# Order of the gathers of experts 0 and 2, and the place where expert 0's y is weighed

## What was changed

Behind expert 1, the rows of expert 2 are gathered second and those of expert 0 third. The three multiplications that weigh the y of expert 0 move on VectorE from behind `h_low(1, 1)`, ahead of `hidden(1, 3)`, to behind `hidden(1, 5)`. The place of the weighings of the other experts, the slots and all instructions stay the same.

```diff
@@ -1267,7 +1267,7 @@
                 w_low(e + 1, 0)
                 hidden(e, 2)
                 h_low(e, 1)
-                if e < E - 1:
+                if 1 < e < E - 1:
                     weigh_transposed(e - 1)
                 if e == 1:
                     count_extras()
@@ -1278,6 +1278,8 @@
                 h_low(e, 3)
                 w_low(e + 1, 2)
                 hidden(e, 5)
+                if e == 1:
+                    weigh_transposed(0)
                 h_low(e, 4)
                 w_low(e + 1, 3)
                 h_low(e, 5)
@@ -1415,7 +1417,7 @@
 
             pool.wait_ge(gather_listed, 1)
             pool.wait_ge(rows_stored, 16 * NG)
-            for e in (1, 0, 2):
+            for e in (1, 2, 0):
                 gather(e)
             pool.wait_ge(lists_ready, 2)
             pool.wait_ge(x2_stored, 16 * (NG - 1))
```

## What the kernel has to compute

```python
def _L0_ffn_ref(x, router_w, gate_w, up_w, down_w):     # E = 8 experts, F = 688, K = 2 per row
    xf = x.reshape(-1, h)                                # 1024 rows of 256
    logits = xf @ router_w.T
    top_v, top_i = jax.lax.top_k(logits, K)
    probs = jax.nn.softmax(top_v.astype(jnp.float32), axis=-1).astype(logits.dtype)
    combine = jnp.sum(jax.nn.one_hot(top_i, E, dtype=x.dtype) * probs[..., None], axis=1)
    g = jnp.einsum('th,efh->etf', xf, gate_w)
    u = jnp.einsum('th,efh->etf', xf, up_w)
    y = jnp.einsum('etf,ehf->eth', jax.nn.silu(g) * u, down_w)
    out = jnp.einsum('te,eth->th', combine, y)
...
x = x + _L0_xattn_ref(ctx_512, _layernorm(x, axis=-1), ...)
x = x + _L0_ffn_ref(_layernorm(x, axis=-1), ...)
```

## The kernel as it stood

| What | Value |
|---|---|
| Time, median of 3 runs | 196.85 us (196.35 to 198.28) |
| Time of the profiled execution | 195.71 us |
| Span of the profiled execution | 194.0 us |
| TensorE (PE) busy | 165.8 us, 85% |
| VectorE (DVE) busy | 146.7 us, 76% |
| ScalarE (ACT) busy | 114.8 us, 59% |
| GpSimd (POOL) busy | 88.7 us, 46% |
| Mean granted clock | 0.924 |

### One profiled run, no edit

How to read it: one execution, slowest core, us unless ns; L and a number is a source line. 1 busy time by engine, 2 the same in 40 slices (tenths; PEclk the granted TensorE clock), 3 DMA queues, 4 the chain that set the end, 5 groups by cost and what they waited for, 6 DMA issues and landing times.

```text
span 194.0 us, 3347 instructions
## 1 busy us (share of the span) xinstructions
PE 165.8 (85%) x1132; PEld 153.2 (79%) x1132; DVE 146.7 (76%) x425; ACT 114.8 (59%) x245; POOL 88.7 (46%) x97
## 2 busy tenths in 40 slices
PE   6930359999889999968999999999999999999930
PEld 5830125499888998966999999999999999999920
DVE  5599999888896869869489679679769859865410
ACT  2075999917963654846477477577577587554100
POOL 8250050016500059856827817826836835436260
PEclk9995557999859999999999999999999999999995
DMA  4899200079433011595496397398398222305040
GB/s 84 292 377 367 68 0 0 0 205 332 140 110 115 2 28 35 145 313 150 92 368 118 37 329 207 40 300 231 34 307 241 25 63 22 34 2 58 0 54 0
DMA packets 18498, 25.81 MB, mean 133 GB/s; under 512 B 6832, under 2 KB 12464, under 8 KB 18480
## 3 DMA queue, kind: packets, MB, share of 16 engines
q1 hardware_dynamic: 14464, 20.38, 31.0%
q0 software_dynamic: 3856, 5.06, 16.2%
q10 hardware_dynamic: 160, 0.15, 0.4%
HBM read 21.35 MB, written 4.49 MB: 133 GB/s over the span
## 4 chain that ended last, share of the span: by engine, by line
PE 67%; POOL 8%; DVE 8%; DMA 5%; ACT 5%; issue 4%; ACTq 0%; POOLq 0%; DVEq 0%
PE ps L605 15%; PE ps L570 10%; PE ps L564 10%; PE ps L565 10%; POOL xg L1401 6%; PE ps L447 4%; DMA xg<-xn_rows,gather_ids 3%; PE ps L515 2%; PE ps L616 2%; PE ps L556 2%; POOL out L1411 2%; PE ps L462 2%; PE ps L465 2%; PE ps L485 2%; PE ps L398 1%
## 5 line engine op out<-in xcount | busy, mean ns | idle before, releaser
L1411 POOL DMA_INDIRECT out<-y,scatter_ids x24 | 40.5, 1688 | 40.7 <-DVE y L1238 32.6
L564 PE MATMUL ps<-xt_hi,w_hi 128*128 128x288 f32 (+1 forms) x176 | 50.4, 301 | 1.7 <-DVE att L1070 1.7
L565 PE MATMUL ps<-xt_hi,w_lo 128*128 128x288 f32 (+1 forms) x176 | 49.4, 295 | 0.0
L1401 POOL DMA_INDIRECT xg<-xn_rows,gather_ids x24 | 30.6, 1274 | 23.2 <-DVE gather_ids L1212 16.2
L570 PE MATMUL ps<-xt_lo,w_hi 128*128 128x288 f32 (+1 forms) x176 | 38.0, 297 | 0.4 <-DVE xt_lo L1054 0.4
L310 DVE TENSOR_TENSOR w_lo<-raw,w_hi 128x688 fp32r<-128x688 f32 (+2 forms) x42 | 34.8, 849 | 0.2
L564 PEld LDWEIGHTS ps<-xt_hi,w_hi 128*128 128x128 f32 (+1 forms) x176 | 32.7, 186 | 1.9 <-DVE att L1070 1.9
L565 PEld LDWEIGHTS ps<-xt_hi,w_lo 128*128 128x128 f32 (+1 forms) x176 | 32.9, 187 | 0.0
L810 ACT CAST w_hi<-raw 128x688 fp32r<-128x688 f32 (+1 forms) x42 | 32.5, 791 | 0.2
L570 PEld LDWEIGHTS ps<-xt_lo,w_hi 128*128 128x128 f32 (+1 forms) x176 | 28.0, 186 | 0.6 <-DVE xt_lo L1054 0.6
L796 ACT ACTIVATE att<-ps 128x288 f32<-128x288 f32 (+1 forms) x40 | 16.4, 410 | 16.4 <-PE ps L570 15.9
(11 more groups left out here) (188 smaller groups left out, 292.9 us busy)
## 6 DMA issues: line engine op xcount, KB each, us to landing
raw<-in_down SPq DMA_DIRECT2D x8, 640.0 KB, 6.6
raw<-in_gate SPq DMA_DIRECT2D x8, 624.0 KB, 4.4
raw<-in_up SPq DMA_DIRECT2D x8, 624.0 KB, 6.1
xn_rows<-xn SPq DMA_DIRECT2D x2, 528.0 KB, 3.0
xs<-in_x SPq DMA_DIRECT2D x1, 1024.0 KB, 6.9
raw<-in_down_rest SPq DMA_DIRECT2D x16, 48.0 KB, 5.9
raw<-in_gate SPq DMA_DIRECT2D x8, 64.0 KB, 4.4
raw<-in_up SPq DMA_DIRECT2D x8, 64.0 KB, 6.3
```

The lines of the kernel that those rows point to most:

```text
L564: nc.tensor.matmul(out, w_hi[s][:, c:c + width], xt_hi[:, k, :], start=(k == 0), stop=False)
L565: nc.tensor.matmul(out, w_lo[s][:, c:c + width], xt_hi[:, k, :], start=False, stop=False)
L1401: pool.indirect_dma_start(out=xg[e % XG_SLOTS][t][:], out_offset=None, in_=scratch, in_offset=bass.IndirectOffsetOnAxis(ap=gather_ids[0:ro ...
L1411: pool.indirect_dma_start(out=out_rows, in_=y[e % 2][t][:], in_offset=None, out_offset=bass.IndirectOffsetOnAxis(ap=scatter_ids[0:rows, c: ...
```

## Timing with the edit

Slower: a run takes 2.2% more time than it did.

The changed kernel took 200.59 us (median of 4 runs, 199.84 to 202.37) against 196.97 us for the kernel before in its own 4 runs: a ratio of 1.0219, 95% interval 1.0163 to 1.0276. It is slower by about 2.2%, outside the predicted range. All ratios here are taken from fast runs alone, those not well above the fastest of their kernel, and so are not the quotients of the medians (here 1.018). The profiled execution took 199.84 us, with a span of 198.1 us and a mean granted clock of 0.908 (before: 194.0 us and 0.924).

The account below looks back on a forecast made before the run. TensorE, stopping twice for gathered rows, was taken as the bound; the 1.66 us saved goes into waiting, and 0.9 us for weighings plus 0.1 for transposes make 1.0 us slower: 197.8 us, range 196.5 to 199.8.

Parts of the forecast that it names:

- TensorE's 1.66 us stop in front of block 5: Expert 1's blocks: expert 2's rows, now second, land by 85.6 us; the stop goes and TensorE ends the blocks 1.7 us earlier.
- The end of the wait stays the landing of the rows gathered third: Ahead of the transposes of expert 2's rows: the third place, now expert 0's rows, still lands at 89.4 to 90.2 us.
- The transposes wait for two weighings more: Behind that landing, two weighings of 0.47 us put the transposes near 91.1 instead of 90.21; six instead of four add 0.1.
- are spent waiting: TensorE around experts 1 and 2: the 1.66 us saved goes into the later wait, so the sum is 1.0 us slower.
- a stop of nearly 4 us: Slow side, TensorE: such a stop could lower the granted clock, or expert 3's gather come late, 1 to 3 us more.
- GpSimd's scatter of expert 0 moves to about 90.2 us: GpSimd: scatter moves from 88.51 to about 90.2 us, expert 3's last gather from 97.44 to about 99.
- expert 3's rows come just in time: Expert 3's last gather, at about 99 us, should just allow the use of its rows near 106.
- The strongest other side: Expert 0's rows land 1.5 us earlier than the third place did, by queue load; about 0.7 us gained, 196.1 us.

## Afterwards

### Why the prediction was wrong

The main cause of the measured outcome: the change put TensorE's separate short stops into one of 4.48 us, in which the granted clock fell to 0.50, from about 90 to 97 us; this stretched the transposes and the down product of expert 1 by 2.1 of the 3.6 us lost. With the stop filled by 28 unused products, and no other edit, the kernel went from a ratio of 1.022 to one of 1.009. The other 1.5 us are the later start of the transposes (1.3 us) and two transposes more (0.16 us).

- *TensorE's 1.66 us stop in front of block 5, the last gate and up block of expert 1, goes away.* Right: it is gone, and the block's product came at 87.73 instead of 89.64 us.
- *The end of the wait stays the landing of the rows gathered third, whichever expert's they are.* Right in substance. They landed at about 91.1 us against 90.2, 0.4 us later once the later start of that execution (0.56 us) is taken off; with the gathers reordered and the weighing at its old place they landed as early as before, so these 0.4 us may be chance. When only the weighing was moved, the gather of expert 2, then the third, ended the wait likewise. The last of these gathers run beside the loads of expert 3's weights: the mean share of the DMA engines from 84 to 88 us was 1.00 before and 0.88 after, and from the start of the issue to the landing the chain has 6.75 us before and 7.16 after. The Trainium skill, on the page "DMA: Bandwidth & Descriptors", section "SWDGE vs HWDGE vs iDMA", has an SDMA engine alternate between the queues that GpSimd fills and those that SyncE fills; a slow landing beside the weights agrees with that, but no run here took the loads away.
- *The transposes wait for two weighings more, 0.9 us, and six run instead of four, 0.1 us; 1.0 us in all.* Right in both terms, 0.87 and 0.16 us; with the 0.4 us of the landing they make 1.5 us.
- *The 1.66 us saved "are spent waiting", so the sum is 1.0 us slower.* This is the step that failed: the sum put the work behind the wait at its old length. It took idle time as worth the same wherever it lies. Saved in front of block 5 and spent behind it, it joined the later stop, and the granted clock fell. The term missing from the sum measured 2.1 us by the chain and 2.6 us by the filled stop. The prediction did name a lower clock behind "a stop of nearly 4 us", at 1 to 3 us, but left it as a tail with 0.20 for slower and a range that ended at 199.8 us.
- *GpSimd's scatter of expert 0 moves to about 90.2 us, and expert 3's rows come just in time.* The scatter came at 91.73 us, a microsecond later than forecast once the later start is taken off, but the rows were in time: their last gather was issued at 100.08 us and its transposes at 109.08 us didn't wait.
- *The strongest other side: expert 0's rows land 1.5 us earlier than the third place had, which gains 0.7 us.* It didn't happen in the changed kernel. By the prediction's own terms it would have gained 1.5 - 1.0 = 0.5 us. With the stop filled, one execution had its gathers issued 1.5 us earlier and its rows landed 1.0 us earlier than in the changed kernel's trace, so the landing does vary.

The trace before had already shown a clock at half, in and behind TensorE's long wait from 12 to 22 us (start:end, length, busy time and number of instructions of TensorE, its weight loads, VectorE, ScalarE and GpSimd, then the granted clock, the DMA share and GB/s):

```profile
12.00:24.00 12.00, 1.35 (x2) 0.50 (x2) 11.45 (x54) 9.93 (x36) 1.16 (x2) 0.59 0.74 252
24.00:28.00 4.00, 1.83 (x3) 0.83 (x3) 3.86 (x22) 4.00 (x8) 1.85 (x5) 0.50 0.00 0
```

That wait is longer than the one forecast, so it settled nothing, but it was reason to give the lower clock a larger chance.

The Trainium skill, on the page "TensorE: Matmul & The Clock Gate", section "HAM oscillation — how this bites in real kernels", describes products that run at the lower clock because TensorE waited for a DMA in front of them. The traces here agree: 0.50, that is 1.2 of 2.4 GHz, in and behind the stop of 4.48 us, and 1.00 when the stop is filled.

Which part of the change costs the time has no simple answer, as the parts depend on each other. With the weighing moved alone the kernel took 200.40 us (ratio 1.015), with the gathers reordered alone 202.48 us (1.029), with both 200.59 us (1.022). The first of these costs only by the clock: with 16 unused products in its stop it took 196.67 us, as before, although its rows landed no earlier. And there was little to win: with no wait for expert 0's rows and its stop filled, 195.97 us, a ratio of 0.9955 (0.9921 to 0.9988), as the weighings themselves take 1.25 us between block 5's product and the transposes.

### What to carry to other kernels

When a change removes one stop of TensorE and the wait behind it has a fixed end (here, a landing), the idle time isn't saved but moved into that wait. Add up the idle time as it will lie afterwards and price a fallen clock on the products behind it, from rows of the same kernel at both levels; here that price, 2.1 us, was larger than what the longer wait itself cost, 1.3 us. A few unused products in the stop are a cheap test of whether the clock is the cause; look in the trace that they don't outlast the wait. And a consumer of gathered rows that only needs their weights waits for the landing as one that needs all of them does, and holds up whatever waits for the banks that it reads.

### What the runs showed of the hardware that was not expected

- The clock fell at stops much shorter than 4.48 us. With the weighing moved alone, TensorE idled 2.15 us, ran two transposes in 0.41 us, idled 0.66 us, and the clock was 0.50 from about 92.3 to 99.2 us in the trace; in all four of its runs the mean clock was 0.910 to 0.912. In the kernel before, stops of 1.66, 0.43 and 0.43 us, with 1.8 us of products between the first and the second, left it at 1.00.
- With the wait for expert 0's rows removed and one stop of 1.81 us, ten runs of one kernel differed: mean clock 0.924 in one, 0.915 to 0.917 in nine; with 13 unused products in that stop it was 0.924 to 0.929 in twelve of twelve. So the same kernel can go either way from run to run; where the clock fell in the nine isn't known, as no trace of one was kept. Even the kernel before had 0.915 in 2 of 19 runs, both at about 198.3 us, and 0.923 to 0.928 in the others, one of which took 198.34 us.
- The length of a stop alone doesn't tell whether the clock falls. In the kernel before it fell at 51.7 us and was 0.50 until 58.5, with no wait of TensorE over 0.40 us in the 5 us ahead of it, and TensorE busy with small products for 1.60 and 1.78 of 2 us (the numbers behind the length of each stretch):

```profile
48.00:50.00 2.00, 1.60 (x19) 1.50 (x17) 1.82 (x6) 1.81 (x5) 0.02 (x1) 1.00 0.38 133
50.00:52.00 2.00, 1.78 (x16) 1.69 (x15) 1.93 (x11) 2.00 (x6) 1.31 (x3) 0.92 0.14 50
52.00:54.00 2.00, 2.00 (x9) 2.00 (x10) 1.51 (x16) 2.00 (x5) 1.33 (x3) 0.50 0.64 222
```
